# First stage of a perceiver layer: weight pieces rounded in pairs, and folding interleaved with rows and queries

**Profile.** How to read it: one execution, slowest core, us unless ns; L and a number is a source line. 1 busy time by engine, 2 the same in 40 slices (tenths; PEclk the granted TensorE clock), 3 DMA queues, 4 the chain that set the end, 5 groups by cost and what they waited for, 6 DMA issues and landing times. The chain is left out here.

```text
span 1739.8 us, 24521 instructions
## 1 busy us (share of the span) xinstructions
PE 1446.0 (83%) x6774; PEld 883.1 (51%) x6792; DVE 1308.2 (75%) x2483; ACT 664.8 (38%) x1305; POOL 114.9 (7%) x184
## 2 busy tenths in 40 slices
PE   3999976887778778776999994898855899897998
PEld 3995434556566656643444442555532344334554
DVE  5889848999999999991688884688864999997111
ACT  3112445666575666660122222555531222222000
POOL 1000000000000000000000001000001233232000
PEclk8558997899899999887999996999977999988999
DMA  5889974445445446537263626011115431300111
GB/s 191 272 291 359 353 251 164 160 167 184 174 149 204 167 138 224 174 109 277 97 230 136 226 97 241 25 46 46 60 48 212 168 122 60 119 2 24 49 60 60
DMA packets 116250, 266.95 MB, mean 153 GB/s; under 512 B 11056, under 2 KB 40144, under 8 KB 113520
## 3 DMA queue, kind: packets, MB, share of 16 engines
q1 hardware_dynamic: 92016, 191.99, 32.0%
q10 hardware_dynamic: 24192, 74.46, 11.6%
HBM read 201.16 MB, written 58.75 MB: 149 GB/s over the span
## 5 line engine op out<-in xcount | busy, mean ns | idle before, releaser
L2087 PE MATMUL psum<-gu,x 128*128 128x512 bf16 x1024 | 236.5, 396 | 33.4 <-DVE silu L2030 20.5
L1364 PE MATMUL psum<-big,lat 128*128 128x512 f32 x512 | 223.8, 598 | 16.3 <-DMA lat<-latent_d 16.3
L2087 PEld LDWEIGHTS psum<-gu,x 128*128 x1024 | 103.6, 101 | 166.2 <-issue 55.2
L1364 PEld LDWEIGHTS psum<-big,lat 128*128 128x128 f32 x512 | 97.7, 192 | 137.1 <-issue 137.1
L1081 PE MATMUL psum<-at_t,kr 128*128 128x512 f32 x256 | 128.9, 650 | 42.4 <-ACT at_t L966 42.4
L1062 PE MATMUL psum<-kr_t,qs 128*128 128x257 f32 x512 | 117.5, 381 | 7.5 <-ACT qs L926 5.0
L1970 ACT ACTIVATE mid<-mq 128x512 bf16 (+1 forms) x64 | 40.3, 629 | 191.8 <-POOL mq L283 191.8
L658 PE MATMUL psum<-big 128*128 128x512 f32 x256 | 112.4, 602 | 0.8 <-ACT big L580 0.8
L2116 PE MATMUL psum<-down,shared 128*128 128x512 bf16 x512 | 112.2, 381 | 0.2
L1062 PEld LDWEIGHTS psum<-kr_t,qs 128*128 128x128 f32 x512 | 95.6, 190 | 29.9 <-issue 12.7
L1081 PEld LDWEIGHTS psum<-at_t,kr 128*128 128x128 f32 x256 | 49.9, 205 | 102.9 <-issue 96.7
(11 more groups left out here) (185 smaller groups left out, 2671.0 us busy)
## 6 DMA issues: line engine op xcount, KB each, us to landing
w<-in_gate_up SPq DMA_DIRECT2D x18, 1024.0 KB, 5.6
rows<-in_bit_w ACTq DMA_DIRECT2D x32, 512.0 KB, 7.1
big<-in_gate_up SPq DMA_DIRECT2D x16, 1024.0 KB, 8.8
gate_up_q<-q SPq DMA_DIRECT2D x32, 512.0 KB, 3.5
raw<-in_bit_w ACTq DMA_DIRECT2D x32, 512.0 KB, 6.2
gu<-gate_up_q SPq DMA_DIRECT2D x16, 1024.0 KB, 6.4
w<-in_down SPq DMA_DIRECT2D x26, 512.0 KB, 6.3
kv<-in_ctx SPq DMA_DIRECT2D x36, 256.0 KB, 3.2
```

What stands on the lines that cost most here:

```text
L1364: ins = pe.matmul(banks[2 * u + hf], lat[:, u, h, :], wo[:, h, hf * 512:(hf + 1) * 512], start=h == 0, stop=h == H - 1)
L2087: ins = pe.matmul(banks[2 * s + half], x3[:, t, c, :], gu[:, v, half:2 * PPC:2, c * P:(c + 1) * P], start=c == 0, stop=c == JL - 1)
```

**Timings so far.**

| what | value |
|---|---|
| median of three runs | 1728.21 us (1727.13 to 1733.65) |
| the profiled execution: its time, and its span | 1741.63 us, 1739.8 us |
| TensorE matmul busy in the span | 1446.0 us (83%) |
| VectorE busy in the span | 1308.2 us (75%) |
| ScalarE busy in the span | 664.8 us (38%) |
| mean DMA rate over the span | 153 GB/s |

**Reference program.**

```python
q_hk = (hidden_q @ Wq.T).reshape(b, s, H, K)          # hidden_q = layernorm(x)
q_big = jnp.einsum('bshk,hkq->bshq', q_hk, w_kc_q)
q_r = jnp.einsum('bshq,hqr->bhsr', q_big, W_qr)       # H = 16 heads, R = 64
...
scale = 1.0 / jnp.clip(jnp.mean(jnp.abs(w)), 1e-05)   # of each of four attention weights
...
amax = jnp.max(jnp.abs(xb), axis=-1, keepdims=True)   # xb: blocks of 32 of w_down
sexp = jnp.floor(jnp.log2(jnp.where(amax == 0, 1.0, amax))) - emax_elem
scale = jnp.exp2(jnp.clip(sexp, -SCALE_EMAX, SCALE_EMAX))
q = _quantize_elem(xb / scale, ebits, mfrac, max_norm) * scale
```

**Patch.** The pieces of `w_down` are rounded two at a time: every VectorE operation spans both pieces (2048 elements for each partition), the shifted values go back into `w` in place of a buffer of their own, the load of the next pair is requested when the first rounding operation (the one that writes `q`) is done, and a store takes two pieces. The loads past the end, of two pieces and of four heads, fall away. The first four heads are requested by ScalarE after the first pair of row tiles, and the first two pairs of heads are folded between the row tiles. From then on each remaining pair of heads is folded in turn with the two query groups of an earlier pair, and ScalarE's copies and absolute sums are ordered to suit. Queries take PSUM banks 0 to 3 instead of 4 to 7. The core of the diff, without blank lines and new declarations of signals; `over_middle`, which it newly calls, stands ahead of it:

```diff
-        w = sb(st, "w", [P, 2, BLK, BLK])
+        w = sb(st, "w", [P, 2, 2, BLK, BLK])
         c = sb(st, "c", [P, 2, BLK, BLK], BF16)
-        shifted = sb(st, "shifted", [P, BLK, BLK])
-        q = sb(st, "q", [P, 2, BLK, BLK], BF16)
-        most = sb(st, "most", [P, BLK // 2, BLK], BF16)
+        q = sb(st, "q", [P, 2, 2, BLK, BLK], BF16)
+        most = sb(st, "most", [P, 2, BLK // 2, BLK], BF16)
...
-                for v in range(4):
-                    load_head(sp, v, v)
-                for u in range(2):
-                    sp.dma_start(w[:, u, :, :], a["down"][u]).then_inc(w_in[u].sem, 16)
-                def load(i, u):
-                    sp.wait_ge(shifted_ready.sem, shifted_ready.at(2 * i + u + 1))
-                    sp.dma_start(w[:, u, :, :], a["down"][(2 * i + u + 2) % DNE])\
-                        .then_inc(w_in[u].sem, 16)
-                def store(i, u):
-                    sp.wait_ge(q_ready.sem, q_ready.at(2 * i + u + 1))
-                    sp.dma_start(down_q[2 * i + u], q[:, u, :, :].rearrange("p j o -> p (j o)"))\
-                        .then_inc(q_stored[u].sem, 16)
-                load(0, 0)
-                cuts = [(DNE // 2 - 1) * k // 8 for k in (0, 4, 5, 6, 7, 8)]
-                for part in range(5):
-                    with sp.Fori(cuts[part], cuts[part + 1]) as i:
-                        load(i, 1)
-                        store(i, 0)
-                        load(i + 1, 0)
-                        store(i, 1)
-                    if part < 4:
-                        first.load(sp, a, part)
-                load(DNE // 2 - 1, 1)
-                for u in range(2):
-                    store(DNE // 2 - 1, u)
+                def load(n, v):
+                    sp.wait_ge(w_free.sem, w_free.at(n - 1))
+                    sp.dma_start(w[:, v, :, :, :], a["down"][bass.ds(2 * n, 2)]
+                                 .rearrange("m p j o -> p m j o")).then_inc(w_in[v].sem, 16)
+                def store(n, v):
+                    sp.wait_ge(q_ready.sem, q_ready.at(n + 1))
+                    sp.dma_start(down_q[bass.ds(2 * n, 2)].rearrange("m p e -> p m e"),
+                                 q[:, v, :, :, :].rearrange("p m j o -> p m (j o)"))\
+                        .then_inc(q_stored[v].sem, 16)
+                for n in range(2):
+                    load(n, n)
+                for n in range(2, PAIRS):
+                    load(n, n % 2)
+                    store(n - 2, n % 2)
+                    if n >= 5 and n - 5 < 4:
+                        first.load(sp, a, n - 5)
+                for n in range(PAIRS - 2, PAIRS):
+                    store(n, n % 2)
...
-                def piece(u, i):
-                    k = 2 * i + u
-                    dve.wait_ge(w_in[u].sem, w_in[u].at(i + 1))
-                    magnitudes(dve, w[:, u, :, :], c[:, u, :, :]).then_inc(order.sem, order.one())
+                def pair(i, v):
+                    n = 2 * i + v
+                    dve.wait_ge(w_in[v].sem, w_in[v].at(i + 1))
+                    magnitudes(dve, w[:, v, :, :, :].rearrange("p m j o -> p (m j) o"),
+                               c[:, :, :, :].rearrange("p m j o -> p (m j) o"))\
+                        .then_inc(order.sem, order.one())
                     dve.wait_ge(order.sem, order.so_far())
-                    largest(dve, order, c[:, u, :, :], most[:, :, :], amax[:, u, :], order)
+                    largest(dve, order, c[:, :, :, :], most[:, :, :, :], amax[:, :, :], order)
                     dve.wait_ge(order.sem, order.so_far())
-                    block_scales(dve, order, amax[:, u, :], p2[:, u, :], low_e[:, u, :], top[:, u, :],
-                                 low[:, u, :])
-                    shift(dve, order, w[:, u, :, :], c[:, u, :, :], over_first(low_e[:, u, :], BLK),
-                          shifted[:, :, :], shifted_ready)
-                    dve.wait_ge(shifted_ready.sem, shifted_ready.at(k + 1))
-                    dve.wait_ge(q_stored[u].sem, q_stored[u].at(i))
-                    rounded(dve, order, shifted[:, :, :], c[:, u, :, :], q[:, u, :, :],
-                            over_first(top[:, u, :], BLK), over_first(low[:, u, :], BLK), q_ready)
-                base, per = order.so_far(), 2 * (1 + 5 + 4 + 1 + 2)
-                with dve.Fori(0, DNE // 2) as i:
+                    block_scales(dve, order, amax[:, :, :], p2[:, :, :], low_e[:, :, :], top[:, :, :],
+                                 low[:, :, :])
+                    dve.tensor_tensor(out=c[:, :, :, :], in0=c[:, :, :, :],
+                                      in1=over_middle(low_e[:, :, :], BLK), op=ALU.max)\
+                        .then_inc(order.sem, order.one())
+                    dve.wait_ge(order.sem, order.so_far())
+                    dve.scalar_tensor_tensor(out=w[:, v, :, :, :], in0=c[:, :, :, :], scalar=W_SHIFT,
+                                             in1=w[:, v, :, :, :], op0=ALU.mult, op1=ALU.add)\
+                        .then_inc(order.sem, order.one())
+                    dve.wait_ge(order.sem, order.so_far())
+                    dve.wait_ge(q_stored[v].sem, q_stored[v].at(i))
+                    dve.scalar_tensor_tensor(out=q[:, v, :, :, :], in0=c[:, :, :, :], scalar=-W_SHIFT,
+                                             in1=w[:, v, :, :, :], op0=ALU.mult, op1=ALU.add)\
+                        .then_inc(w_free.sem, 1)
+                    dve.wait_ge(w_free.sem, w_free.at(n + 1))
+                    dve.tensor_tensor(out=q[:, v, :, :, :], in0=q[:, v, :, :, :],
+                                      in1=over_middle(top[:, :, :], BLK), op=ALU.min)\
+                        .then_inc(order.sem, order.one())
+                    dve.wait_ge(order.sem, order.so_far())
+                    dve.tensor_tensor(out=q[:, v, :, :, :], in0=q[:, v, :, :, :],
+                                      in1=over_middle(low[:, :, :], BLK), op=ALU.max)\
+                        .then_inc(q_ready.sem, 1)
...
-                with dve.Fori(0, DNE // 2) as i:
+                    block_scales(dve, order, amax[:, :, :], p2[:, :, :], low_e[:, :, :], top[:, :, :],
+                                 low[:, :, :])
+                    dve.tensor_tensor(out=c[:, :, :, :], in0=c[:, :, :, :],
+                                      in1=over_middle(low_e[:, :, :], BLK), op=ALU.max)\
+                        .then_inc(order.sem, order.one())
+                    dve.wait_ge(order.sem, order.so_far())
+                    dve.scalar_tensor_tensor(out=w[:, v, :, :, :], in0=c[:, :, :, :], scalar=W_SHIFT,
+                                             in1=w[:, v, :, :, :], op0=ALU.mult, op1=ALU.add)\
+                        .then_inc(order.sem, order.one())
+                    dve.wait_ge(order.sem, order.so_far())
+                    dve.wait_ge(q_stored[v].sem, q_stored[v].at(i))
+                    dve.scalar_tensor_tensor(out=q[:, v, :, :, :], in0=c[:, :, :, :], scalar=-W_SHIFT,
+                                             in1=w[:, v, :, :, :], op0=ALU.mult, op1=ALU.add)\
+                        .then_inc(w_free.sem, 1)
+                    dve.wait_ge(w_free.sem, w_free.at(n + 1))
+                    dve.tensor_tensor(out=q[:, v, :, :, :], in0=q[:, v, :, :, :],
+                                      in1=over_middle(top[:, :, :], BLK), op=ALU.min)\
+                        .then_inc(order.sem, order.one())
+                    dve.wait_ge(order.sem, order.so_far())
+                    dve.tensor_tensor(out=q[:, v, :, :, :], in0=q[:, v, :, :, :],
+                                      in1=over_middle(low[:, :, :], BLK), op=ALU.max)\
+                        .then_inc(q_ready.sem, 1)
+                base, per = order.so_far(), 2 * (1 + 5 + 4 + 1 + 1 + 1)
+                with dve.Fori(0, PAIRS // 2) as i:
                     order.start(base + i * per)
-                    for u in range(2):
-                        piece(u, i)
+                    for v in range(2):
+                        pair(i, v)
...
-                with act.Fori(0, H // 4) as i:
-                    for pair in range(2):
-                        h0 = 4 * i + 2 * pair
-                        for u in range(2):
-                            act.wait_ge(m_done.sem, m_done.at(h0 + u + 1))
-                            act.activation(m_sb[:, u, :], banks[4 + u][:, 0:R], ACT.Copy)\
-                                .then_inc(m_out.sem, 1)
-                        for u in range(2):
-                            h = h0 + u
-                            act.wait_ge(fold_done.sem, fold_done.at(h + 1))
-                            act.activation(fold[:, :, bass.ds(h * R, R)],
-                                           banks[6 + u][:, :].rearrange("p (c r) -> p c r", c=DT),
-                                           ACT.Copy).then_inc(fold_out.sem, 1)
-                            load_head(act, 2 * pair + u, (h + 4) % H)
-                for v in range(4):
```

(166 more changed lines are left out.)

**After the run.** The kernel now needs 2.4% less time.

The kernel takes 1689.63 us after the change (median of four runs, 1686.14 to 1691.49). The ratio to the kernel before is 0.9759, with a 95% interval of 0.9723 to 0.9796: about 41 us less by the ratio, 38.6 us by the medians (1728.21 and 1689.63). One further execution of the kernel before took 7426.42 us and is left out of the ratio; it was not traced, and its cause is open. The profiled execution after the change took 1691.49 us, its span is 1689.7 us.

A forecast was written before the change was run, and what follows sets the result against it. TensorE sets the pace and gains about 50 us, less perhaps 6 us, but transfers end near 220 us; the first stage ends near 218 us instead of 252, about 34 us go: 1694 us, between 1676 and 1714 us.

The forecast's parts named there:

- main mechanism: First stage, TensorE: folds of 64 columns between query groups of 512 run near clock 1.00, costing about half, 49 us.
- The clock of the folds: Folds between queries: granted clock stays near 1.00 instead of 0.51, so folds cost about 49 us instead of 56.3 + 42.5.
- The strongest way to the other side: Mixed stretch granted 0.50 throughout, six pairs' queries (82 us) take twice that: about 1795 us; slower by over 0.5%: 0.07.
- The folds among the rows: Two of eight pairs folded among the rows: some 8 us hide, less perhaps 6 us of held-up rows.
- The transfers: First stage: 5.5 MB of loads go, 59 MB left take 176 us at 337 GB/s, ending near 220 us.
- VectorE, right in size: Rounding pieces in pairs: VectorE needs about 150 us instead of 168 us busy and no longer limits.
- The start: End of the first stage before the change: 252 us, from which it goes to near 218 us.

**Why the prediction was right, and which of its terms were wrong.**

The forecast of 1694 us (1676 to 1714) holds the 1689.63 us measured, and its main mechanism, that TensorE folds at a higher clock once the folds stand between the queries, is what the runs show. That the sum came as near as it did is in part luck: two errors, of about 18 and 13 us, were opposed.

**The main cause.** Before the change two engines needed almost the same time for the first stage, and the change shortened both. TensorE folded 16 heads with matmuls of 64 columns in one stretch, mostly at a granted clock of 0.50 (1.2 GHz), and only then did the queries. In one trace of the unchanged kernel the queries ended at 231.6 us and VectorE's pieces, rounded one at a time, at 236.4 us; in the other at 249.7 and 239.6 us. After the change the queries end at 197.4 us and the pieces at 192.3 us, and the kernel takes 1689.63 us, about 41 us less by the ratio of the runs. Each half alone gains next to nothing: with the new order on TensorE and ScalarE but pieces one at a time it took 1725.1 us, TensorE standing 40.33 us for VectorE; with pieces in pairs but the old order it took 1731.23 us.

**The clock of the folds, right.** The prediction let the folds cost about half, 49 instead of 98.8 us, if the clock stayed near 1.00 in the mixed stretch, where folds and queries take turns. It did, at 0.96 to 1.00, and the 32 matmuls of a pair's fold that took 7.03 us take 3.68 us between queries. All folds took 57.7 us and not 49, mostly because the second pair, folded among the rows, still ran at 0.50 in that trace (12.3 us). With the last six pairs folded one behind the other, ahead of all queries, four of them fell back to 0.50 and the kernel took 1716.11 us, 26.5 us more by the medians (28.7 us by the ratios to the kernel before). Most of that is the clock: the four pairs took 48.1 us, and four pairs between queries take 24.6 us; about 3 us were waits for a head's weights. The strongest way to the other side, that the mixed stretch would be granted 0.50 throughout, did not come. The 1795 us given for it are not what its terms give: 1728 us, 82 us for the queries of six pairs taking twice as long, less the 8 us that hide, are 1802 us.

**The folds among the rows, too small.** The prediction let 8 us of folding hide among the row tiles and charged 6 us for held-up rows, 2 us net. (With the folds halved that makes 49.8 + 8 - 6 = 51.8 us for TensorE; the prediction's "about 50 us, less" another 6 does not add up, but it goes on with an end near 200 us, and the queries end at 197.4 us.) With the first two pairs folded behind the last row tile, and the rest of the change kept, the kernel took 1703.57 us, so this part is worth 13.9 us. The rows were held up by 6.6 us (50.0 against 43.4 us), about as estimated; but behind the rows the two pairs take 12.6 us even at the full clock (43.2 to 55.8 us), all of which is hidden, and a wait of 3.2 us for a head's weights and a first query group in part at the low clock come behind them, which the change avoids. The two parts of the new order, mixing and folding among the rows, are 26.5 + 13.9 = 40.4 us when undone one at a time; with both undone and the pieces still in pairs the kernel took 1731.23 us, 41.6 us more than with the change, so here they add up.

**The transfers, wrong.** The prediction divided the 59 MB left by the 337 GB/s of the old query stretch (143 to 252 us), let them start at 45 us and so end near 220 us, and put the end of the stage at 218 us; it gives no step between the two. That rate was not the most that could be had. The trace before has a stretch in which DMA moved 392 GB/s:

```profile
143.00:160.00 17.00, 17.00 (x41) 7.58 (x40) 15.50 (x34) 3.49 (x6) 2.44 (x4) 1.00 1.02 392
```

After the change DMA moves 411 GB/s from 100 to 150 us, and 290 instead of 198 GB/s ahead of 45 us, so some 4 of the 59 MB have gone by then. TensorE shows no wait for a transfer from 46.7 us on, and the queries end at 197.4 us. Whether larger transfers or earlier requests raised the rate is not shown. With the four heads and the pair of pieces past the end loaded again, 5.5 MB, the kernel took 1691.73 us, 2.1 us more, which is hardly clear of the spread; so the bytes saved are at most a small part of the gain. The Trainium skill, "DMA: Bandwidth & Descriptors", section "Where 436 GB/s comes from", puts the ceiling of the ports at 435 GB/s and says that for transfers between HBM and SBUF an HBM limit of about 358 binds. The 411 GB/s held over 50 us here, in a kernel on one core, is above the second figure and below the first, so for this kernel the measurement decides against the second.

**VectorE, right in size, without a price.** The prediction gave the pairs about 150 us and said that VectorE then no longer limits. The size is right: from 46 to 192.3 us VectorE is busy almost throughout. An operation on both pieces took 2304 ns against twice 1225 ns for single ones. The Trainium skill, "VectorE: DVE Perf Modes", section on the trn2 errata, says that a latency is paid once for each instruction, so one large tile pays it once, and gives (N+151)/0.96 ns for an fp32 add; that is 2291 ns for 2048 elements, used here as an estimate for a related operation, and the trace agrees. But the prediction put no price on the pairs, and single pieces would have limited more than the 168 us of busy time that it counted for them: with 12.3 us of waits for stores and smaller gaps they ended at 234.4 us in the new order, 189 us after the 45 us at which it started counting, and the kernel gained 3 us.

**The start, taken from one trace.** The prediction took 252 us for the end of the stage before from an execution of 1741.63 us, while the median was 1728.21 us, 13 us less. A second trace of the same kernel, with a span of 1723.8 us, has three pairs and a part of a fourth folded at the full clock and the queries done 18 us earlier. So the end before was taken some 13 us too late. The end after was put some 18 us too late, by the transfers: 34 us were forecast, and the start of cross attention moved by 52 us between the first two traces. The two errors nearly cancel, and 38.6 us by the medians, about 41 us by the ratio, is what is left of the 52. That the spread of the runs of before (1721 to 1744 us) comes from the folds' clock is likely: of 31 runs the five slowest (1739 us and more) had a mean granted clock of 0.893 to 0.895 over the whole kernel, the five fastest 0.905 to 0.909. But only two executions were traced.

**What to carry to other kernels.**

When two engines finish a stage within a few microseconds of each other, shortening either one gains next to nothing; look for the second-latest end in the timeline before counting a gain, and change both. Where narrow matmuls are granted the low clock although TensorE is never idle, try them between wide ones: here they then ran at the full clock but for a few microseconds. A mean transfer rate of one order of the work is no ceiling for another, and one trace is not enough where the granted clock of a stretch varies between executions.

**What the runs showed of the hardware that was not expected.**

A TensorE that is busy all the time can be granted the half clock: in one trace of the unchanged kernel it was busy 48.00 of 48 us with matmuls of 64 columns and their weight loads at a granted clock of 0.50, after about 25 us of the same work mostly at the full clock, and with the 512-column queries behind it the clock was back, 0.98 over their stretch. How long the folds keep the full clock was not the same each time: none of the eight pairs in one execution, three and a part of a fourth in another. What makes the clock fall is not separated here. In the traces it fell shortly behind a wait of TensorE (0.63 us in that trace, 2.87 us in the kernel that folds the last six pairs ahead of all queries, 0.79 us between queries in the kernel that loads 5.5 MB more), but one wait of 0.63 us between queries, in the kernel that folds the first two pairs behind the rows, was not followed by a fall. And DMA's busy share says little of what is left: 0.94 went with 337 GB/s before the change and 1.03 with 411 GB/s after it, 10% more share for 22% more bytes a second, with a different mix of transfers.
